# A graph layer with routed experts: the router's sort, interleaved with the node sums, is placed at a stride of two steps

**Profile.** How to read it: one execution, slowest core, us unless ns; L and a number is a source line. 1 busy time by engine, 2 the same in 40 slices (tenths; PEclk the granted TensorE clock), 3 DMA queues, 4 the chain that set the end, 5 groups by cost and what they waited for, 6 DMA issues and landing times.

```text
span 4108.8 us, 46450 instructions
## 1 busy us (share of the span) xinstructions
PE 2513.7 (61%) x8346; PEld 1557.6 (38%) x8346; DVE 1960.9 (48%) x5219; ACT 1095.3 (27%) x2841; POOL 2899.7 (71%) x2979
## 2 busy tenths in 40 slices
PE   3766555665555666667666664876676666667620
PEld 2444434444444443334443443543343333333310
DVE  8677777787778533333333335322222222222229
ACT  4364222222222322222222221322122212222210
POOL 3477777777777777777777774777777777777750
PEclk9877777777777778887878776898888888888865
DMA  4144444445444444444444443322222222222226
GB/s 147 62 107 111 109 108 106 117 107 97 112 109 108 123 115 115 115 115 114 115 116 116 115 116 90 85 46 46 43 46 41 43 41 43 44 37 46 41 82 251
DMA packets 329588, 380.23 MB, mean 93 GB/s; under 512 B 187900, under 2 KB 255349, under 8 KB 329440
## 3 DMA queue, kind: packets, MB, share of 16 engines
q0 software_dynamic: 121408, 268.68, 28.0%
q1 hardware_dynamic: 205120, 107.19, 9.0%
q10 hardware_dynamic: 2912, 2.75, 0.2%
HBM read 316.47 MB, written 61.89 MB: 92 GB/s over the span
## 4 chain that ended last, share of the span: by engine, by line
PE 28%; POOL 26%; issue 22%; DVE 16%; DVEq 5%; ACT 1%; DMA 1%; POOLq 0%; SPq 0%; ACTq 0%
POOL big L643 25%; PE ps L943 24%; DVEq L1292 4%; DVE big L1047 4%; DVE big L1048 3%; DVE big L1057 2%; DVE big L1058 2%; DVE big L1293 2%; PE ps L892 1%; PE ps L894 1%; POOL big L656 1%; DVE big L1555 1%; PE ps L870 1%; ACT junk L698 1%; DVE mid L1283 1%
## 5 line engine op out<-in xcount | busy, mean ns | idle before, releaser
L622 POOL DMA_INDIRECT gathered<-h_d,idx_slot x1776 | 1744.7, 982 | 584.4 <-issue 507.0
L943 PE MATMUL ps<-gathered,mid 128*128 128x280 f32 x3552 | 1333.6, 518 | 589.7 <-issue 394.7
L643 POOL DMA_INDIRECT big<-tab_d,big x1080 | 1027.8, 952 | 329.1 <-issue 329.1
L943 PEld LDWEIGHTS ps<-gathered,mid 128*128 128x128 f32 x3552 | 772.2, 241 | 969.2 <-issue 589.8
L1293 DVE TENSOR_TENSOR big<-big,ps 128x280 f32 x888 | 396.2, 446 | 955.0 <-PE ps L943 778.6
L981 PE MATMUL ps<-late,weights 128*128 128x512 f32 (+1 forms) x832 | 410.7, 645 | 402.2 <-ACT gathered L806 395.6
L768 ACT ACTIVATE oh_hi<-digit_axis,big 128x64 bf16<-128x64 f32 x1024 | 350.3, 342 | 950.7 <-PE ps L949 909.7
L1283 DVE SCALAR_TENSOR_TENSOR mid<-iota_c,big,idx_slot 128x256 f32<-128x256 f32 x888 | 428.1, 482 | 27.5 <-DVE big L1058 5.3
L990 PE MATMUL ps<-weights,gathered 128*128 128x256 f32 x1568 | 390.9, 393 | 39.1 <-ACT gathered L806 39.1
L981 PEld LDWEIGHTS ps<-late,weights 128*128 128x128 f32 x832 | 167.0, 216 | 622.0 <-ACT gathered L806 426.0
L769 ACT ACTIVATE oh_lo<-digit_axis,big 128x128 bf16<-128x128 f32 x1024 | 396.1, 387 | 0.0
(11 more groups left out here) (272 smaller groups left out, 1724.5 us busy)
## 6 DMA issues: line engine op xcount, KB each, us to landing
gathered<-h_d,idx_slot POOLq DMA_INDIRECT x1776, 2.8
y_d<-mid SPq DMA_DIRECT2D x48, 512.0 KB, 3.0
big<-tab_d,big POOLq DMA_INDIRECT x1080, 2.4
weights<-y_d SPq DMA_DIRECT2D x16, 1024.0 KB, 7.7
idx_slot<-pairs_d SPq DMA_DIRECT2D x888, 2.0 KB
sums_d<-big SPq DMA_DIRECT2D x36, 360.0 KB, 2.3
gathered<-y_d SPq DMA_DIRECT2D x8, 1024.0 KB, 7.9
h_d<-gathered SPq DMA_DIRECT2D x25, 280.0 KB, 2.3
```

What stands on the lines that cost most here:

```text
L622: nc.gpsimd.indirect_dma_start(gathered[:, j, t, :], None, h_d[:, :], bass.IndirectOffsetOnAxis(ap=idx_slot[:, j, t, 1:2].bitcast(I32), ax ...
L643: nc.gpsimd.indirect_dma_start(edge_ring[:, g, q, :], None, tab_d[:, :], bass.IndirectOffsetOnAxis(ap=gat_slot[:, g, q:q + 1], axis=0)).th ...
L943: last = nc.tensor.matmul(ps_step[j % PRING], onehot[:, j, t, :], gathered[:, j, t, :], start=(t == 0), stop=(t == WIN - 1))
```

**Timings so far.**

| | before |
|---|---|
| median of 3 runs | 4110.87 us (4110.05 to 4114.77) |
| profiled execution, its own time | 4110.61 us |
| its span in the trace | 4108.8 us |
| granted TensorE clock, mean | 0.793 |
| busy: PE / DVE / ACT / POOL | 2513.7 / 1960.9 / 1095.3 / 2899.7 us |
| line 622, gathers of the node sums | 1776, 1744.7 us |
| line 943, matmuls of the node sums | 3552, 1333.6 us |

**Reference program.**

```python
h = layernorm(x) @ W.T + b                               # first layer
x = x + segment_sum(h[dst], src, num_segments=N)         # 200000 edges, unsorted
z = layernorm(x)                                         # second layer
e = leaky_relu(a_src[src2] + a_dst[dst2])                # 131072 edges and loops
alpha = segment_softmax(e, dst2)
scores = layernorm(segment_sum(alpha * (z @ W_gat)[src2], dst2) + b_gat).mean(heads)
w, i = softmax(top_k(scores, 2))
x = x + sum_e(gate_e * (gelu(z @ W1[e] + b1[e]) @ W2[e] + b2[e]))
```

**Change tried.** The function `place` gets a parameter: by how many steps it moves on between entries. For the router's sort it is 2; for the second chunk's sort it stays 1. A turn's begin and end stay one step apart, and the place of the flags stays four steps behind the entry before it. The entries and their order are the same.

```diff
-        def place(entries, first, last):
+        def place(entries, first, last, stride=1):
             share = 0.02
             while True:
                 where, at, spent = [], first, 0.0
...
                     if spent >= share:
-                        at, spent = at + 1, 0.0
+                        at, spent = at + stride, 0.0
                     if entry[0] == "flags":
                         at += 4
...
         SIDE = place(second, RING, C_STEPS[0] - 20)
-        SIDE += place(route, SIDE[-1][0] + 2, STEPS - 24)
+        SIDE += place(route, SIDE[-1][0] + 2, STEPS - 24, 2)
```

**Forecast.** GpSimd's gathers were taken to bound the node sums. Of 43 us excess in the router's sort, 23 us stay; of 26 us of waits, less one 5.4 us wait, about 20 us go: 4091 us, between 4068 and 4112.

**Outcome.** The kernel needs nearly the same time, 0.32% more.

| | before | after |
|---|---|---|
| median | 4109.76 us (8 runs) | 4123.53 us (8 runs) |
| ratio, 95% interval | | 1.0032 [1.0021, 1.0043] |
| span of the profiled execution | 4108.8 us | 4122.1 us |

The kernel became slower by 0.32%, 13 to 14 us, where a gain of about 20 us was forecast. The loss lies wholly inside the node sums: the last add began at 2526.0 us before and at 2540.2 us after, and the stages behind it take 1582.8 and 1581.9 us.

What follows compares the result with a forecast made beforehand.

Steps and rivals of the forecast that it cites:

- First step: Node sums: GpSimd's gathers, two a step, set the pace; 2.51 us a step behind the router's sort, 2.72 inside.
- The step that failed: Router's sort: gathers of 1.008 against 0.953 us, 23 us over 206 steps, are VectorE's price and stay.
- The term beside it: Router's sort: GpSimd's waits for ring slots and indices, from the turns, shrink; 26 us can go, about 20 expected.
- The strongest other side: Router's sort: any step with it present is slower; 184 more steps, 39 us more, 4150 us; chance of slower 0.07.

**Why the prediction was wrong.**

**The main cause.** The sort's work on VectorE is mostly compares, each a minimum or maximum of two operands of up to 576 columns. A gather that starts while VectorE runs a compare with both operands in SBUF is held until about that compare's end. With an entry of the sort in every step VectorE set the pace (2.62 us from compare to compare), and the hold, about 0.1 us in most of the steps, filled time in which GpSimd would have waited anyway. With an entry in every second step GpSimd sets the pace, more of its gathers start early in a compare, and every hold is paid, 0.27 us for each of 171 compare stages (a minimum and a maximum) in place of an unpaid 0.14 us. All gathers together grew by 25.0 us (1744.7 to 1769.7 us) and GpSimd's idle time fell by 12.1 us; the sum, 12.9 us, is nearly the whole loss. Moving one operand of the compares to PSUM, with VectorE's instructions as many and as long, took the changed kernel from 4123.5 to 4077.2 us, and left the kernel before where it was (4108.9 us). So the thinner sort is worth 32 us where nothing is held, and the holds take 46 us back.

**First step: GpSimd's gathers pace the node sums.** This is right behind the sort (2.51 us a step) and, after the change, inside it. It was wrong inside the sort before: between turns VectorE went from compare to compare with hardly a wait, and GpSimd followed it. With one operand of the compares in PSUM and an entry still in every step the time stayed (4108.87 us, ratio 0.9997 [0.9987, 1.0006]), since the gathers gave 20.4 us and idle time took 18.6 us. A busy engine with hardly a wait in the profile was not the one that set the pace; its instruction had stretched to fill the gap.

**The step that failed: the longer gather is a price of VectorE's work, 23 us, which the change moves and does not lessen, so it stays.** The prediction saw the longer gather (1.008 against 0.953 us) and took it for a fixed sum that VectorE's compares cost, however they are spread. It was no cost before, as the run with the operand in PSUM shows, and it did not stay: VectorE's busy share fell from 78% to 57%, a gather still took 1.010 to 1.015 us, over nearly twice as many steps, and what the gathers took above 0.946 us while the sort ran went from 27 to 53 us. The hold depends on when a gather starts within a compare (0.50 us longer at 0.1 us in, 0.13 us at 0.5 us in), and the kernel before kept most of its held gathers late in a compare (137 started 0.43 to 0.62 us in, 31 earlier; after, 63 and 113). The timeline of single gathers shows this; the means by stretch, on which the prediction stood, do not.

**The term beside it: the waits at the turns go, about 20 us.** The mechanism was right, the size was over. TensorE's wait at the turns fell from 137 to 2 us in the stretch read, and GpSimd's idle time by 12.1 us. One reason is that 46 of the waits which the sum counted inside the sort, 32.4 us in all, hold the 0.30 us that lies ahead of every gather anyway; above it they were 18.6 us, and the sum took off only the 0.04 us a step seen behind the sort. Where the holds are taken out, spreading the sort is worth more than was forecast, 32 us (4077.2 against 4108.9 us): GpSimd's idle time is 29.1 us less there.

**The strongest other side: each step with the sort in it is slower, 4150 us.** It came out slower, but not by that. With the sort's entries in every third step, so with some 185 more steps beside the sort, the kernel took 4121.9 us against 4123.5 with every second. The count of compares sets the cost. Nor is it the turns (4118.8 us with all of them left out), and TensorE's clock does not set it either: from 1900 to 2400 us the kernel before made 398 gathers at a granted clock of 0.79, and its variant with the operand in PSUM 397 at 0.75.

The Trainium skill, SBUF — State Buffer, "Who interferes with whom", says that a VectorE instruction with two SBUF inputs contends with a GpSimd instruction that reads SBUF, and that one with at most one SBUF input, outside VectorE's two-port performance modes, does not contend. The trace agrees: in the kernel before, the 440 gathers that began within the add with an operand in PSUM took 0.945 us in the mean and none over 0.96 us, and the 341 that began within a compare took 1.085 us in the mean. Of 13 that began within a `tensor_scalar` with one SBUF input 5 took over 1.0 us; whether those ran in such a mode no run here shows.

What stays open: which read at a gather's start is held, and whether another placing of the entry within its step, at a phase that no gather meets, would give the 46 us back with the operands in SBUF. Neither was tried. Nor was the one-hot build moved, which runs in every step: in the kernel of 4077.2 us 40 of the 46 gathers over 1.0 us that are left while the sort runs began within it. And the PSUM runs read there whatever lay in the banks: what it costs to bring a real operand of each compare to PSUM is not shown.

**What to carry to other kernels.**

Where two engines interfere, a longer instruction on one of them may be slack and not cost: before counting it as either, look which of the two engines goes round without a wait, and in which phase they meet. Thinning out work on the engine that sets the pace can hand the pace to the other, as here, and from then on the other's hidden stalls are paid in full. Beside software gathers on GpSimd in a loop, two-operand work on VectorE can be cheaper when one operand lies in PSUM anyway; here that took 46 us off the kernel, without the price of bringing it there.

**What the runs showed of the hardware.**

- An indirect gather of 128 rows takes 0.946 us on GpSimd in the median and up to 1.5 us when it starts inside a 0.75 us VectorE compare of 576 columns with both operands in SBUF. It is held to about the end of the one instruction, not of the pair: started 0.6 us into the two compares it was 0.02 us longer, at 0.8 us 0.47 us.
- With one operand of the compare in PSUM the hold is gone: of the 188 gathers that began within such a compare in the kernel of 4077.2 us none took over 0.951 us.
- The one-hot build on VectorE (0.48 us, two operand tiles in SBUF) holds gathers too: 0.15 us when they start 0.2 us into it, nothing at 0.4 us.
- The compare itself hardly pays: 752 ns with an entry in every step and both operands in SBUF, 751 ns with one in PSUM.
- Two engines with nearly equal periods fell into step here: with an entry in every step GpSimd's own 2 x (0.946 + 0.30) = 2.49 us were drawn out to VectorE's 2.62 us, with a hold of about 0.1 us in most of the steps.
